# A transformer layer on one core: the context's scratch in DRAM laid out by part, row, head and token

### What does this kernel compute?

```python
scores = jnp.einsum('bhqd,bhkd->bhqk', q, k) * scaling   # x (16, 512, 384), adj (16, 512, 512)
scores = scores + attn_bias[:, None, :, :]
attn = jax.nn.softmax(scores, axis=-1)
ctx = jnp.einsum('bhij,bhjd->bhid', attn, v)
ctx = ctx.transpose(0, 2, 1, 3).reshape(b, n, d)
attn_out = ctx @ wo + bo
x = _rmsnorm(x + attn_out, alpha1, gamma1)
ff = jax.nn.silu(x @ w1 + b1) @ w2 + b2
x = _rmsnorm(x + ff, alpha2, gamma2)
# afterwards: out = layernorm(x_in + x)
```

### What does the change do?

The scratch tensor is declared with the head inside the row, (batch, part, row, head, token) in place of (batch, head and row, part, token). With the seven parts of 16 rows merged, a head's store walks DRAM with two dimensions (112 rows at one stride, 512 tokens) where it had three; each row stays 2 KB of contiguous memory. The load of a batch's context, which read 14 KB of contiguous memory for each of 128 partitions, reads seven pieces of 2 KB for each. On SBUF's side the partition of a head and row is now row times 8 plus head, so the host orders the rows of wo and bv in that way.

```diff
     def store_context(self, sp, ctx_dram, b, h):
         sp.wait_ge(self.ctx_staged, H * b + h + 1)
-        sp.dma_start(ctx_dram[b, h * ROWS:(h + 1) * ROWS, :, :].rearrange("r k n -> k r n"),
+        sp.dma_start(ctx_dram[b, :, :, h, :].rearrange("k r n -> (k r) n"),
                      self.ctx_stage[0:V_COLS, h % 2, :]).then_inc(self.ctx_stored[h % 2], DMA)
 
     def load_context(self, sp, ctx_dram, b):
-        sp.dma_start(self.ctx_raw[:, :, :], ctx_dram[b]).then_inc(self.ctx_loaded, DMA)
+        sp.dma_start(self.ctx_raw[:, :, :], ctx_dram[b].rearrange("k r h n -> (r h) k n")).then_inc(self.ctx_loaded, DMA)
 
             def load_first_context(i):
                 parts = slice(2 * i, min(2 * i + 2, CTX_PARTS))
-                sp.dma_start(shared.ctx_raw[:, parts, :], ctx_dram[0, :, parts, :]).then_inc(shared.ctx_loaded, DMA)
+                sp.dma_start(shared.ctx_raw[:, parts, :], ctx_dram[0, parts].rearrange("k r h n -> (r h) k n"))\
+                    .then_inc(shared.ctx_loaded, DMA)
 
-    ctx_dram = nc.dram_tensor("ctx_dram", (B, P, CTX_PARTS, N), FP32, kind="Internal").ap()
+    ctx_dram = nc.dram_tensor("ctx_dram", (B, CTX_PARTS, ROWS, H, N), FP32, kind="Internal").ap()
 
     def by_rows(v):
         heads = v.reshape(H, KT, ROWS, -1)
-        return heads.transpose(1, 0, 2, 3).reshape(v.shape)
+        return heads.transpose(1, 2, 0, 3).reshape(v.shape)
```

### What does the profiler show before the change?

The page is one execution under the profiler, slowest core; times in us unless marked ns, Lnnn a source line. Parts: engine busy times, 40 slices in busy tenths (PEclk is TensorE's granted clock), DMA queues, the critical chain, the costliest instruction groups (busy, mean ns, idle before and its releaser), DMA issues. The chain is left out here.

```text
span 1993.7 us, 35755 instructions
## 1 busy us (share of the span) xinstructions
PE 1874.3 (94%) x8800; PEld 1625.1 (82%) x8800; DVE 1344.5 (67%) x2584; ACT 1128.8 (57%) x2101; POOL 1339.2 (67%) x1310
## 2 busy tenths in 40 slices
PE   6998999999999999999886999999999999999998
PEld 5777778777787777877664999999999999999997
DVE  6777777777777777777776655565666566566645
ACT  2776777777777777777675334444443344444433
POOL 2866677766776667766878666666666776666743
PEclk9999999999999999999997999999999999999999
DMA  5544554445445454465542212222211122222011
GB/s 168 154 129 124 156 134 136 136 130 160 133 127 141 133 154 133 133 167 146 142 133 78 112 45 80 84 84 84 84 60 59 53 80 84 84 84 84 16 40 40
DMA packets 137224, 214.59 MB, mean 108 GB/s; under 512 B 37216, under 2 KB 66400, under 8 KB 135264
## 3 DMA queue, kind: packets, MB, share of 16 engines
q1 hardware_dynamic: 137184, 214.13, 36.5%
HBM read 108.93 MB, written 41.94 MB: 76 GB/s over the span
## 5 line engine op out<-in xcount | busy, mean ns | idle before, releaser
L680 POOL TENSOR_TENSOR p_lo<-probs,p_hi 128x512 fp32r<-128x512 f32 x512 | 651.4, 1298 | 297.5 <-ACT p_hi L827 213.6
L980 DVE CUSTOM_DVE_ANT_0 row_logits<-ps_r,adj_s 128x512 f32<-128x512 f32 x512 | 351.4, 686 | 189.9 <-PE ps_r L1190 169.7
L820 ACT ACTIVATE probs<-probs 128x512 f32<-128x512 f32 x512 | 314.4, 624 | 92.7 <-DVE probs L992 92.3
L992 DVE TENSOR_TENSOR probs<-ps_c,adjT_s 128x512 f32<-128x512 f32 x512 | 337.6, 683 | 35.4 <-PE ps_c L1202 19.0
L827 ACT ACTIVATE p_hi<-probs 128x512 fp32r<-128x512 f32 x512 | 300.2, 620 | 0.0
L1727 DVE TENSOR_TENSOR h_lo<-hidden,h_hi 128x512 fp32r<-128x512 f32 x192 | 171.2, 893 | 169.0 <-ACT h_hi L1631 168.9
L1838 PE MATMUL ps_y<-w_hi,h_hi 128*128 128x384 f32 x768 | 257.9, 336 | 0.0
L1190 PE MATMUL ps_r<-k_rows,q_rows 96*128 96x512 f32 x512 | 203.0, 424 | 57.9 <-DMA k_rows<-weights_hi 46.6
L1838 PE MATMUL ps_y<-w_hi,h_lo 128*128 128x384 f32 x768 | 256.8, 334 | 0.0
L1838 PE MATMUL ps_y<-w_lo,h_hi 128*128 128x384 f32 x768 | 256.8, 334 | 0.0
L1217 PE MATMUL ps_g<-p_hi,v_s 128*112 128x512 f32 x512 | 215.9, 422 | 27.6 <-POOL p_lo L680 17.5
(11 more groups left out here) (118 smaller groups left out, 3762.2 us busy)
## 6 DMA issues: line engine op xcount, KB each, us to landing
ctx_dram<-ctx_stage SPq DMA_DIRECT2D x128, 224.0 KB
k_rows<-weights_hi SPq DMA_DIRECT2D x282, 96.0 KB, 2.8
ctx_raw<-ctx_dram SPq DMA_DIRECT2D x15, 1792.0 KB, 7.4
q_rows<-weights_lo SPq DMA_DIRECT2D x188, 96.0 KB, 2.3
adj_s<-in_adj SPq DMA_DIRECT2D x64, 256.0 KB, 3.6
adjT_s<-in_adjT SPq DMA_DIRECT2D x64, 256.0 KB, 3.3
rows<-in_x SPq DMA_DIRECT2D x16, 768.0 KB, 6.0
z<-in_x SPq DMA_DIRECT2D x16, 768.0 KB, 4.6
```

Source lines behind the costliest of these rows:

```text
L680: pool.tensor_tensor(p_lo[:, h % 2, kt, :], probs[:, h % 2, kt, :], p_hi[:, h % 2, kt, :].bitcast(FP32), ALU.subtract).then_inc(p_lo_done, 1)
L820: nc.scalar.activation(probs[:, h % 2, kt, :], probs[:, h % 2, kt, :], ACT.Exp).then_inc(exp_done, 1)
L980: nc.vector.tensor_tensor_reduce(out=row_logits[:, :], in0=ps_r[qt % 2][:, :], in1=adj_s[:, qt, :], scale=-1.0, scalar=BIG, op0=ALU.add, o ...
L992: nc.vector.tensor_tensor(probs[:, h % 2, kt, :], ps_c[kt][:, :], adjT_s[:, kt, :], ALU.add).then_inc(logits_ready, 1)
```

### How fast was the old version?

| | before |
|---|---|
| time, median of 3 runs | 1999.5 us (1997.25 to 2005.88) |
| the profiled execution: time | 1995.5 us |
| the profiled execution: span | 1993.7 us |
| granted TensorE clock, mean | 0.976 of full speed |
| TensorE matmuls busy | 1874.3 us (94%) |
| VectorE busy | 1344.5 us (67%) |
| ScalarE busy | 1128.8 us (57%) |
| GpSimd busy | 1339.2 us (67%) |
| DMA | 214.59 MB, mean 108 GB/s |

### Did it help?

Faster: a run takes 1.5% less time than it did.

| | before | after |
|---|---|---|
| time, median of 4 runs, the profiled one among them | 1998.4 us (1995.56 to 2005.88) | 1969.5 us (1968.81 to 1973.04) |
| span of the profiled execution | 1993.7 us | 1967.2 us |
| ratio after / before | | 0.9846, 95% interval 0.9826 to 0.9865 |
| TensorE matmuls busy | 1874.3 us | 1872.9 us |

A forecast was written before the change was run, and what follows sets the result against it. The prediction saw TensorE busy in attention, losing time to late inputs that hang on SyncE's queue. Sooner keys (15 us) plus staging (9.2 us) made 24 us, nothing given back: 1976 us, 1952 to 1999 in 8 of 10 cases.

The forecast's parts named there:

- The price of the store: In SyncE's queue, the two-dimensional store would issue in about 0.34 us, like the output's store, not 0.87: 0.53 us less.
- How much of it reaches the keys: In attention, four stores (heads 1 to 4) precede the last stacking; keys up to 2.1 us sooner, 30 us over 14 batches.
- the half: Of 30 us for sooner keys, 15 us counted, since some of SyncE's queue steps wait for VectorE's maxima.
- The staging buffer, 9.2 us: In attention, ScalarE's 51.4 us wait for stores to free its staging buffer would shrink, gaining the 9.2 us that reached TensorE.
- The feed-forward phase: Nothing given back there: its load, 7.4 us to landing, is issued two batches ahead, early even if 2 KB pieces doubled that.
- The other side that the prediction named: Slower store transfer or loads hold up TensorE in early feed-forward, VectorE and ScalarE absorb the rest: 2003 us; slower, chance 0.08.

### Why was the prediction right, and where one of its steps was wrong?

The prediction was 1976 us, between 1952 and 1999, faster with a chance of 0.70. The kernel took 1969.5 us, at a ratio of 0.9846 (0.9826 to 0.9865) to the kernel before.

**The main cause.** One queue, SyncE's, issues the DMAs, and in nearly every batch (14 stalls before, 13 after) TensorE stalls until the last nine that stack the next keys have landed. The store's new shape brings them in earlier in two ways: its own issue takes the queue 0.36 us in place of 0.87 us, and the nine behind it get through sooner (on average they take 5.65 us to issue in place of 5.97 us, and TensorE starts 1.77 us behind the last issue in place of 2.18 us). With one unused row in the scratch that made the store three-dimensional again, the outermost dimension of size 7, and all else as after, the kernel took as long as before (ratio 0.9991, 0.9977 to 1.0004). With the new store and a small DMA behind each that made the queue as slow as before, the ratio was 0.9936 (0.9917 to 0.9955). So of the 1.5% the queue's time carries about 0.9%, and about 0.6% goes with what else the shape changes. The split is rough: the two ratios come from two comparisons, and two further builds of the new kernel gave 0.982, by which the queue's time would carry 1.2%. In the trace with the small DMAs 4.3 us of what was left lie in thirteen steady batches, 0.33 us each, and 5.2 us in the first batch.

**The price of the store: right.** The prediction took it from the output's store of two dimensions, 0.34 us; it was 0.36 us. What made the old one dear is told by a run that kept three dimensions but put the 16 rows outside and the 7 parts inside, so that its output is wrong but its work the same: 0.61 us. The third dimension costs 0.24 us, and the 7 outermost 0.26 us.

**How much of it reaches the keys: the size and the reason right, the half a guess.** The prediction counted four stores of heads 1 to 4, 2.1 us, and took half because the queue also waits for VectorE's maxima, which made 15 us. It took the four for one full stretch of the queue, and that was not so: the stretch holds those of heads 3 and 4, with two loads of the bias (0.91 us) between the latter and the nine. Up to head 3's store nothing was gained (30.12 us from the copy of head 0 before, 30.14 us after), as the queue waited longer for the maxima instead (92.8 us in place of 57.5 us over the whole of the attention phase). From head 3's store to the last nine stacking DMAs the queue needed 7.29 us before and 6.20 us after, so it is the stores of heads 3 and 4 that came through in full, 1.1 us in each of 14 batches or 15 us. With the quicker landing a steady batch became shorter by 1.6 us. With the small DMA behind the stores of heads 1 to 4 alone the time was that with it behind all eight (ratios 0.9933 and 0.9936), so the other four stores carry nothing. TensorE's wait for the keys fell from 46.6 to 28.7 us, by 17.9 us.

**The staging buffer, 9.2 us: the step that was wrong.** ScalarE waited 51.4 us for stores to free its buffers, 9.2 us of that reached TensorE, and the prediction added them to the sum. The wait did vanish (to 0.4 us), and TensorE's part of it fell to 1.2 us. But it was not worth anything by itself: the kernel before with a third staging buffer, which had no such wait left and the old store, took 0.4% longer than before (ratio 1.004, 1.0025 to 1.0055). TensorE only came to its stall on the keys sooner, and that grew from 46.6 to 57.5 us. The two waits stood one behind the other in front of the same deadline, and only the deadline counts. The longer stall also cost clock: behind it the matmuls took 0.63 us in place of 0.40 us for about 5 us, against about 3 us behind a stall of before, and the granted clock over its runs was 0.965 to 0.968, against 0.971 to 0.974.

**What the prediction did not have: the landing of other DMAs.** The sum came out near the truth by luck in this part, because another term took the place of the wrong one. The stacking DMAs are issued behind a store, and they landed later when the store was the old one. The median from issue to landing over 282 of them was 2.8 us before, 2.9 us with the unused row and 3.0 us with three buffers, all with 7 outermost; it was 2.4 to 2.6 us in the six runs with 16 or 112 outermost. TensorE was released 2.26 us after the last issue before, 2.33 us with the unused row and 2.33 us with three buffers; and 1.57 us after, 1.55 and 2.00 us in the two further builds of the new kernel, 1.52 us with 16 outermost and 1.52 us with the small DMAs. Two groups, and what parts them is the size of the store's outermost dimension, 7 or not.

The packets fit a wider spread: 112 pieces of 2 KB either way, but 1152 small packets of 4 bytes more after, 9 for each of the 128 stores, and 16 - 7 = 9. The Trainium skill, in "DMA: Bandwidth & Descriptors", section "Why a DMA increments its semaphore by 16 and not by 1", has it that a copy runs on the largest number of engines up to 16 that divides the slowest dimension of both sides, that each of them posts one semaphore write, and that the issuing sequencer writes the rest. The trace agrees in the difference, as 7 writes before and 16 after would give it. The 0.26 us that the issue loses with 16 outermost would fit the writes that the sequencer no longer makes; that this is what the time is spent on no run here shows. Nor does one show on which engines a store of 7 lies, how long the old store itself took to land (its landings are not in the trace), or that the keys' packets stand behind its packets; that is argued from the two groups.

**The feed-forward phase: right.** The prediction expected nothing to be given back. The loads in 2 KB pieces landed in 7.8 us in place of 7.4 us, and from the last head's copy to the end both kernels took 925.5 us.

The other side that the prediction named, slower transfers and loads that hold up TensorE for 2003 us, did not come: the store landed in 2.5 us, the DMAs behind it sooner than before, and the loads, though 0.4 us slower, were still in time.

The first batch was 6.1 us shorter after than before. A stall on the keys of 3.0 us was gone, TensorE was busy for 2.0 us less at a granted clock of 0.97 against 0.92, and its wait for GpSimd's low parts was 1.2 us shorter. This too goes with the outermost size: the first batch took 66.9, 65.1 and 66.5 us with 7 (before, the unused row, three buffers), and 60.8, 61.8, 61.7 and 63.2 us without it (after, 16 outermost, the small DMAs behind all stores and behind four). Why the first batch gains so much more than the others stays open.

### What carries over to other kernels?

When one queue issues nearly all DMAs, find the DMA whose landing an engine waits for, and count the issue time of everything in the unbroken stretch ahead of it: each 0.5 us there came through almost in full, and what stood elsewhere in the queue was free. The stretch begins behind the queue's last wait: what is saved ahead of that only makes the wait longer. Write a DMA so that the outermost dimension is a multiple of 16, as 16 and 112 are here, and mergeable dimensions merge; a size of 7 made it dearer to issue, and the DMAs behind it landed later. Before two waits of a chain are added up, ask whether they end at the same deadline: taking away the earlier one may only lengthen the later one.

### What did the hardware show that was not expected?

- The issue of a DMA of 224 KB took 0.87, 0.61 or 0.36 us in the same queue with the same bytes and the same 2 KB pieces, by the number and the order of its dimensions alone.
- A DMA of 512 bytes from one partition to DRAM took 0.26 us to issue, less than the 0.52 us of the one that gathers the maxima from 128 partitions into one.
- DMAs issued behind a store with 7 outermost took longer themselves, though they had not changed: nine of them took 5.97 us to issue in place of 5.65 us, and TensorE's release came 2.18 us behind the last issue in place of 1.77 us, on average.
- Behind TensorE's stalls the matmuls took 0.63 us for a while, then 0.40 us again: the two levels of the clock, 1.2 and 2.4 GHz. This lasted some 5 us with a stall of 4.3 us, and some 3 us with stalls of 3.7 and 1.6 us. With stalls of 4.1 us on average the mean granted clock of most batches was 0.95, with those of 3.3 and 2.3 us (before and after) 0.97. Waits that grew by 2.5 us in all went with 12.5 us of slower matmuls in one pair of executions; by the medians of the comparison the whole loss was 7.6 us.
